# Constant matmuls between the weight turns of a macaron block, one Newton step on VectorE, and new orders

## The diff under test

TensorE gets a stage `warm`: a matmul of a constant (the negative identity, spread to 512 columns) whose result nobody reads. `warm:0` is fourteen of them, once the first block reciprocals are there; 18 more single ones stand between the other stages. The refinement of the first group's inverse deviation goes from GpSimd to VectorE (`rstd:0`). `ones` moves to GpSimd's start, and all four tables are written anew; below are TensorE's before the first `turn_h`, whole, and the starts of VectorE's and GpSimd's. Constants 13 to 17 stand in the attention, between `score:2` and `turn_q:12`, and `warm:18` at the very end.

```diff
 TENSOR_ORDER = """
-    w_turn:0 w_turn:1 w_sub:0 w_turn:2 w_turn:3 w_sub:1 w_turn:4 w_sub:2 w_turn:5 w_sub:3 w_sub:4 turn_x:0
-    w_turn:6 w_turn:7 turn_x:1 w_sub:5 w_sub:6 w_sub:7 gate_up_left:0 gate_up_right:0 turn_x:2 gate_up_left:1
-    w_turn:8 gate_up_right:1 w_turn:9 turn_x:3 w_sub:8 gate_up_left:2 w_turn:10 w_sub:9 gate_up_right:2 turn_x:4
-    w_sub:10 w_turn:11 gate_up_left:3 w_sub:11 gate_up_right:3 turn_x:5 turn_h:0 gate_up_left:4 h_sub:0
+    warm:0 w_turn:0 w_turn:1 w_turn:2 w_sub:0 w_sub:1 w_turn:3 warm:1 warm:2 warm:3 warm:4 w_sub:2 warm:5 warm:6
+    w_turn:4 warm:7 turn_x:0 warm:8 w_sub:3 warm:9 warm:10 w_turn:5 w_sub:4 w_turn:6 w_turn:7 warm:11 w_sub:5
+    w_sub:6 turn_x:1 gate_up_left:0 w_sub:7 gate_up_right:0 gate_up_left:1 w_turn:8 turn_x:2 gate_up_right:1
+    w_turn:9 w_sub:8 gate_up_left:2 w_sub:9 turn_x:3 w_turn:10 gate_up_right:2 w_turn:11 gate_up_left:3 w_sub:10
+    turn_x:4 w_sub:11 gate_up_right:3 turn_x:5 warm:12 turn_h:0 gate_up_left:4 h_sub:0 gate_up_right:4 turn_h:1
...
 VECTOR_ORDER = """
-    w_top:0 w_den:0 w_rs:0 w_top:1 w_den:1 w_grid_y:0 w_grid_y:1 w_grid_code:0 w_grid_code:1 w_rs:1 w_top:2
-    w_den:2 w_top:3 w_rs:2 w_grid_y:2 x_top:0 w_den:3 w_rs:3 x_den:0 w_grid_y:3 x_rc:0 w_top:4 w_grid_code:2
+    w_top:0 w_den:0 w_rs:0 w_top:1 w_den:1 w_grid_y:0 w_rs:1 w_grid_code:0 w_grid_y:1 rstd:0 w_top:2 w_top:3
+    w_den:2 w_grid_y:2 w_grid_code:1 w_rs:2 w_den:3 w_grid_y:3 x_top:0 x_den:0 w_grid_code:2 x_rc:0 w_rs:3
...
 GPSIMD_ORDER = """
-    consts:0 w_norm:0 power:0 w_norm:1 w_quant:0 w_norm:2 power:1 x_norm:0 w_quant:1 w_norm:3 w_quant:2
-    x_quant:0 w_quant:3 w_norm:4 x_norm:1 power:2 w_norm:5 x_quant:1 x_norm:2 w_quant:4 w_quant:5 h_norm:0
+    ones:0 consts:0 w_norm:0 power:0 w_norm:1 power:1 w_quant:0 w_norm:2 x_norm:0 w_quant:1 w_norm:3 w_quant:2
+    x_quant:0 w_norm:4 w_quant:3 x_norm:1 power:2 w_norm:5 x_quant:1 w_quant:4 x_norm:2 w_quant:5 h_norm:0
...
-    POOL_NEWTON = (0, 2)
+    POOL_NEWTON = (2,)
...
+            def warm(k):
+
+                if k == 0:
+                    pe.wait_ge(wsem["rs"], 1)
+                elif "turn_b" in held:
+                    pe.wait_ge(*held[("duo", 0, 0)])
+                bank = duo[0][:, 0, :] if "turn_b" in held else turn_b
+                for _ in range(14 if k == 0 else 1):
+                    pe.matmul(pieces(bank, HK), neg_ident[:, :],
+                              neg_ident[:, :].unsqueeze(1).broadcast_to([P, HK, P]), start=True, stop=True)
```

More of the change, by code:

```diff
@@ L34 @@
 TENSOR_ORDER = """
-    w_turn:0 w_turn:1 w_sub:0 w_turn:2 w_turn:3 w_sub:1 w_turn:4 w_sub:2 w_turn:5 w_sub:3 w_sub:4 turn_x:0
-    w_turn:6 w_turn:7 turn_x:1 w_sub:5 w_sub:6 w_sub:7 gate_up_left:0 gate_up_right:0 turn_x:2 gate_up_left:1
-    w_turn:8 gate_up_right:1 w_turn:9 turn_x:3 w_sub:8 gate_up_left:2 w_turn:10 w_sub:9 gate_up_right:2 turn_x:4
-    w_sub:10 w_turn:11 gate_up_left:3 w_sub:11 gate_up_right:3 turn_x:5 turn_h:0 gate_up_left:4 h_sub:0
-    gate_up_right:4 turn_h:1 down:0 h_sub:1 gate_up_left:5 turn_h:2 gate_up_right:5 h_sub:2 down:1 turn_h:3
@@ new lines @@
+    w_turn:4 warm:7 turn_x:0 warm:8 w_sub:3 warm:9 warm:10 w_turn:5 w_sub:4 w_turn:6 w_turn:7 warm:11 w_sub:5
+    w_sub:6 turn_x:1 gate_up_left:0 w_sub:7 gate_up_right:0 gate_up_left:1 w_turn:8 turn_x:2 gate_up_right:1
+    w_turn:9 w_sub:8 gate_up_left:2 w_sub:9 turn_x:3 w_turn:10 gate_up_right:2 w_turn:11 gate_up_left:3 w_sub:10
+    turn_x:4 w_sub:11 gate_up_right:3 turn_x:5 warm:12 turn_h:0 gate_up_left:4 h_sub:0 gate_up_right:4 turn_h:1
+    down:0 h_sub:1 gate_up_left:5 turn_h:2 gate_up_right:5 h_sub:2 down:1 turn_h:3 down:2 h_sub:3 turn_x:6
@@ new lines @@
+    down:3 gate_up_left:6 turn_x:7 gate_up_right:6 turn_h:4 gate_up_left:7 h_sub:4 turn_q:0 gate_up_right:7
+    turn_q:1 score:0 down:4 score:1 score:2 warm:13 turn_q:2 score:3 score:4 pv:0 score:5 turn_h:5 pv:1 pv:2
+    score:6 pv:3 turn_q:3 down:5 score:7 score:8 turn_o:0 turn_q:4 score:9 score:10 pv:4 score:11 turn_h:6
+    score:12 pv:5 pv:6 pv:7 turn_h:7 down:6 turn_q:5 down:7 score:13 turn_q:6 warm:14 score:14 score:15 pv:8
+    turn_o:1 turn_q:7 score:16 score:17 pv:9 score:18 score:19 warm:15 pv:10 pv:11 score:20 score:21 warm:16
@@ new lines @@
+    turn_q:8 score:22 pv:12 score:23 turn_q:9 turn_o:2 score:24 pv:13 pv:14 pv:15 score:25 score:26 turn_q:10
+    score:27 turn_o:3 pv:16 turn_q:11 score:28 score:29 pv:17 score:30 warm:17 turn_q:12 score:31 pv:18 score:32
+    pv:19 score:33 turn_q:13 score:34 score:35 pv:20 pv:21 turn_q:14 score:36 score:37 pv:22 turn_o:4 score:38
+    pv:23 score:39 turn_q:15 score:40 pv:24 score:41 score:42 pv:25 score:43 turn_o:5 score:44 pv:26 pv:27
+    score:45 score:46 turn_x:8 turn_o:6 score:47 pv:28 pv:29 pv:30 pv:31 gate_up_left:8 turn_o:7 turn_x:9
@@ new lines @@
+    gate_up_right:8 turn_x:10 gate_up_left:9 turn_x:11 gate_up_right:9 gate_up_left:10 gate_up_right:10
+    gate_up_left:11 gate_up_right:11 turn_h:8 turn_x:12 h_sub:8 turn_x:13 gate_up_right:12 gate_up_left:12
+    down:8 gate_up_left:13 turn_h:9 turn_x:14 gate_up_right:13 turn_x:15 h_sub:9 gate_up_left:14 turn_h:10
+    gate_up_right:14 h_sub:10 down:9 turn_h:11 gate_up_left:15 gate_up_right:15 h_sub:11 down:10 turn_h:12
+    down:11 turn_h:13 down:12 turn_h:14 down:13 turn_h:15 down:14 down:15 warm:18
@@ L55 @@
 """
 VECTOR_ORDER = """
-    w_top:0 w_den:0 w_rs:0 w_top:1 w_den:1 w_grid_y:0 w_grid_y:1 w_grid_code:0 w_grid_code:1 w_rs:1 w_top:2
-    w_den:2 w_top:3 w_rs:2 w_grid_y:2 x_top:0 w_den:3 w_rs:3 x_den:0 w_grid_y:3 x_rc:0 w_top:4 w_grid_code:2
-    w_grid_code:3 w_grid_y:4 w_grid_code:4 w_grid_y:5 x_ns:0 x_grid_y:0 x_grid_code:0 w_den:4 w_grid_code:5
-    w_rs:4 w_grid_y:6 w_top:5 w_den:5 w_grid_y:7 w_grid_code:6 x_top:1 w_grid_code:7 rstd:1 x_lo:0 x_den:1
-    x_rc:1 w_grid_y:8 x_ns:1 w_grid_code:8 x_grid_y:1 w_rs:5 x_grid_code:1 x_top:2 w_grid_y:9 x_den:2 x_lo:1
@@ L62 @@
[L62 to L86, removed]
@@ L87 @@
-    add_y:10 h_den:15 h_rs:15 h_grid_y:29 h_lo:12 h_grid_code:29 add_y:11 h_grid_y:30 h_grid_code:30 h_lo:13
-    h_grid_y:31 add_y:12 h_grid_code:31 h_lo:14 add_y:13 h_lo:15 add_y:14 add_y:15
+    w_top:0 w_den:0 w_rs:0 w_top:1 w_den:1 w_grid_y:0 w_rs:1 w_grid_code:0 w_grid_y:1 rstd:0 w_top:2 w_top:3
+    w_den:2 w_grid_y:2 w_grid_code:1 w_rs:2 w_den:3 w_grid_y:3 x_top:0 x_den:0 w_grid_code:2 x_rc:0 w_rs:3
+    w_grid_code:3 w_grid_y:4 w_grid_y:5 w_grid_code:4 w_top:4 x_ns:0 x_grid_y:0 w_den:4 x_grid_code:0
@@ new lines @@
+    w_grid_code:5 w_top:5 w_rs:4 w_grid_y:6 w_den:5 w_grid_y:7 w_grid_code:6 x_top:1 w_grid_code:7 rstd:1 w_rs:5
+    x_den:1 x_rc:1 w_grid_y:8 w_grid_code:8 x_ns:1 x_lo:0 x_grid_y:1 x_grid_code:1 w_grid_y:9 w_grid_code:9
+    mul_left:0 x_lo:1 w_grid_y:10 w_grid_code:10 x_top:2 x_den:2 x_rc:2 w_grid_y:11 mul_right:0 w_grid_code:11
+    h_top:0 x_lo:2 mul_left:1 h_den:0 h_rs:0 x_grid_y:2 mul_right:1 x_grid_code:2 h_top:1 mul_left:2 h_den:1
+    h_grid_y:0 x_ns:2 x_lo:3 h_grid_code:0 h_rs:1 h_grid_y:1 h_grid_code:1 mul_right:2 h_grid_y:2 x_lo:4
@@ new lines @@
+    h_grid_code:2 h_top:2 h_den:2 mul_left:3 h_rs:2 h_grid_y:3 h_grid_code:3 mul_right:3 h_grid_y:4 h_top:3
+    h_grid_code:4 h_den:3 h_rs:3 x_lo:5 h_grid_y:5 mul_left:4 x_top:3 mul_right:4 h_grid_code:5 h_grid_y:6
+    x_den:3 h_grid_code:6 x_ns:3 x_rc:3 h_grid_y:7 h_grid_code:7 add_y:0 h_top:4 x_grid_y:3 h_den:4 mul_left:5
+    x_grid_code:3 h_rs:4 add_y:1 h_grid_y:8 add_y:2 mul_right:5 h_grid_code:8 x_lo:6 h_top:5 h_den:5 h_grid_y:9
+    h_grid_code:9 add_y:3 attn_stats:0 h_rs:5 x_lo:7 mul_left:6 attn_rstd:0 ln_apply:0 mul_right:6 h_grid_y:10
@@ new lines @@
+    h_grid_code:10 q_parts:0 mul_left:7 h_top:6 mul_right:7 q_parts:1 h_den:6 h_rs:6 h_top:7 add_y:4 h_grid_y:11
+    h_grid_code:11 q_parts:2 h_grid_y:12 h_den:7 h_grid_code:12 h_rs:7 h_grid_y:13 h_lo:5 h_grid_code:13
+    o_copy:0 h_grid_y:14 q_parts:3 h_grid_code:14 add_y:5 rsum:0 h_grid_y:15 context:0 h_grid_code:15 q_parts:4
+    h_lo:6 o_copy:1 h_lo:7 add_y:6 q_parts:5 add_y:7 attn_stats:1 q_parts:6 attn_rstd:1 q_parts:7 ln_apply:1
+    rsum:1 o_copy:2 q_parts:8 context:1 rsum:2 q_parts:9 o_copy:3 context:2 q_parts:10 rsum:3 context:3
@@ new lines @@
+    q_parts:11 ln_stats:3 q_parts:12 o_copy:4 q_parts:13 rstd:3 x_top:4 q_parts:14 x_den:4 o_copy:5 x_rc:4
+    rsum:4 x_top:5 q_parts:15 x_den:5 context:4 x_grid_y:4 x_grid_code:4 x_ns:4 rsum:5 context:5 o_copy:6 x_rc:5
+    x_lo:8 rsum:6 x_ns:5 context:6 x_grid_y:5 o_copy:7 x_grid_code:5 rsum:7 context:7 x_lo:9 mul_left:8
+    ln_stats:4 x_lo:10 mul_right:8 h_top:8 mul_left:9 h_den:8 x_lo:11 h_rs:8 rstd:4 mul_right:9 h_grid_y:16
+    x_top:6 h_grid_code:16 x_den:6 mul_left:10 x_rc:6 h_grid_y:17 x_ns:6 h_grid_code:17 mul_right:10 x_top:7
@@ new lines @@
+    x_grid_y:6 x_den:7 x_grid_code:6 h_top:9 h_top:10 x_rc:7 mul_right:11 x_lo:12 h_den:9 h_den:10 mul_left:11
+    h_rs:9 x_grid_y:7 x_ns:7 h_rs:10 x_grid_code:7 x_lo:13 h_grid_y:18 h_grid_code:18 h_grid_y:19 mul_left:12
```

(59 more changed lines are left out.)

## What the kernel has to compute

```python
def fp4_quant_dequant(x):            # blocks of 16 along the last dim
    scale = max(max(|xb|) / 6, 1e-12)
    q = _GRID[searchsorted(_MID, |xb / scale|)] * sign(xb) * scale
def fp4_linear(x, w):
    return einsum('bsk,nk->bsn', fp4_quant_dequant(x), fp4_quant_dequant(w))
def ffn(x, w_gate, w_up, w_down):    # 256 -> 704 -> 256
    h = silu(fp4_linear(x, w_gate)) * fp4_linear(x, w_up)
    return fp4_linear(h, w_down)
def attention(x):                    # q = k = v = x, 16 heads of 16, causal, S = 512
    ...
x = x + 0.5 * ffn(layernorm(x))
x = x + attention(layernorm(x))
x = x + 0.5 * ffn(layernorm(x))      # x: (16, 512, 256) float32
```

## The kernel as it stood

| | |
|---|---|
| median of 3 runs | 224.93 us (223.85 to 225.72) |
| the profiled execution | 225.57 us, span of its slowest core (7) 223.8 us |
| spans of the 8 cores | 221.0 to 223.8 us |
| mean granted clock | 0.992 on cores 0, 5 and 7, 1.000 on the others |
| PE (TensorE matmul) busy | 184.4 us, 82% |
| DVE (VectorE) busy | 179.9 us, 80% |
| ACT (ScalarE) busy | 141.1 us, 63% |
| POOL (GpSimd) busy | 123.7 us, 55% |

### Its profile

One profiled execution on the slowest core, in us unless ns is written; L12 is line 12 of the kernel. 1 busy time (PEld: TensorE's weight loads), 2 busy tenths in 40 slices (PEclk: granted clock), 3 DMA queues, 4 the chain that ended last, 5 costly groups with the idle time before them and its releaser, 6 DMA issues. The chain is left out here.

```text
span 223.8 us, 4080 instructions; the slowest of 8 cores (221.0 to 223.8 us)
## 1 busy us (share of the span) xinstructions
PE 184.4 (82%) x1330; PEld 146.9 (66%) x1330; DVE 179.9 (80%) x465; ACT 141.1 (63%) x280; POOL 123.7 (55%) x156
## 2 busy tenths in 40 slices
PE   0014698999998889889988789979998979999994
PEld 0013377999997877455754345434697969999893
DVE  4399959888987699896589678996589998999951
ACT  4548997686665148968457788986654364764520
POOL 1669678647589410775226435658452584776530
PEclk9999999999999999999999999997999999999999
DMA  5950000000000000000000000000000000000111
GB/s 155 241 179 0 3 0 0 3 1 0 3 0 0 1 4 0 0 3 0 0 0 3 0 3 1 0 4 0 3 0 1 0 3 0 23 3 23 50 50 47
DMA packets 4037, 4.52 MB, mean 20 GB/s; under 512 B 304, under 2 KB 3760, under 8 KB 4016
## 3 DMA queue, kind: packets, MB, share of 16 engines
q1 hardware_dynamic: 4016, 4.26, 6.5%
HBM read 3.21 MB, written 1.05 MB: 19 GB/s over the span
## 5 line engine op out<-in xcount | busy, mean ns | idle before, releaser
L729 PE MATMUL duo<-gu_hi,xT_hi 128*128 128x352 f32 x128 | 43.0, 337 | 1.1 <-DVE hb L929 1.1
L660 ACT ACTIVATE prob<-duo 128x768 f32<-128x768 f32 (+1 forms) x48 | 40.3, 884 | 5.2 <-PE duo L795 4.8
L730 PE MATMUL duo<-gu_lo,xT_hi 128*128 128x352 f32 x128 | 41.4, 325 | 0.0
L502 POOL TENSOR_TENSOR hb<-hb,h_rs 128x704 f32<-128x704 f32 x16 | 22.2, 1390 | 28.9 <-DVE h_rs L947 28.8
L523 POOL TENSOR_SCALAR_AFFINE_SELECT prob<-prob 128x512 f32<-128x512 f32 x32 | 20.5, 651 | 29.5 <-ACT prob L660 29.2
L732 PE MATMUL duo<-gu_hi,xT_lo 128*128 128x352 f32 x128 | 31.2, 325 | 0.0
L630 ACT ACTIVATE mags<-hb 128x352 f32<-128x352 f32 x32 | 15.0, 469 | 20.5 <-DVE hb L956 14.2
L729 PEld LDWEIGHTS duo<-gu_hi,xT_hi 128*128 128x128 f32 x128 | 24.5, 191 | 2.3 <-issue 1.9
L765 PE MATMUL near<-dn_hi,hT_hi 128*128 128x256 f32 x80 | 23.3, 291 | 2.4 <-DVE xT_lo L923 1.0
L730 PEld LDWEIGHTS duo<-gu_lo,xT_hi 128*128 128x128 f32 x128 | 24.4, 191 | 0.0
L809 PE MATMUL near<-prob,vext 128*32 128x512 f32 (+3 forms) x256 | 22.2, 449 | 1.6 <-POOL prob L523 0.9
(11 more groups left out here) (127 smaller groups left out, 455.8 us busy)
## 6 DMA issues: line engine op xcount, KB each, us to landing
out<-x SPq DMA_DIRECT2D x8, 128.0 KB, 1.7
w_src<-in_L_ffn_w_down SPq DMA_DIRECT2D x2, 352.0 KB, 8.9
x<-in_L_attn_x SPq DMA_DIRECT2D x2, 256.0 KB, 5.7
x<-in_L_attn_x SPq DMA_DIRECT2D x1, 512.0 KB, 9.3
w_src<-in_L_ffn_w_gate SPq DMA_DIRECT2D x1, 384.0 KB, 3.2
...
```

Source lines behind the costliest of these rows:

```text
L502: pool.tensor_tensor(h, h, per_block(h_rs[:, i % 2, :], HB), ALU.mult).then_inc(q["h_norm"], 1)
L660: act.activation(prob[k][:, 2 * hp:2 * hp + 2, :], duo[hp][:, :, 0:width], ACT.Exp, scale=float(HD) ** -0.5).then_inc(at["probs"], 1)
L729: pe.matmul(o, hi[:, k, :], gu_hi[:, k, col:col + HALF], start=(k == 0), stop=False)
L730: pe.matmul(o, hi[:, k, :], gu_lo[:, k, col:col + HALF], start=False, stop=False)
```

## On the chip

The kernel now needs 3.0% more time.

The changed kernel takes 231.49 us (median of 6 runs, 231.22 to 232.46) against 224.98 us before: ratio 1.0303, 95% interval 1.0266 to 1.0339. It is slower by 3%.

What follows compares the result with a forecast made beforehand. It took TensorE's slow clock at the start, and its later fall, as the cost to cut: 224.9 - 1.6 - 0.8 + 0.4 + 0.6 = 223.5 us; predicted 223.4 us, range 219.5 to 226.5 us.

Steps and rivals of the forecast that it cites:

- seven constants of 512 columns inside the body, each 512/352 x 0.16 = 0.23 us ... I count 0.4 us.: TensorE, inside the body: seven constants cost 1.6 us if none falls into a wait; counted as 0.4 us lost.
- one term for a new order, at the start: VectorE's start: the Newton step ahead of the first weight's second rounding half delays TensorE's first turn; 0.6 us lost.
- the constants near the end of attention may spare part of it; I count 0.8 us.: TensorE, 150 to 165 us: granted clock falls to 0.89, worth 1.6 us; constants spare 0.8 us of it.
- from about 26 us on: TensorE's start: constants fill the gaps, so matmuls run at full pace from about 26 us.
- The 1.6 us that the sum gives for it: TensorE's start: gain from earlier full pace, 0.75 us at a turn and 0.8 us at the first matmuls.
- the long burst costs nothing: TensorE's start: the fillers of the long burst cost nothing, as TensorE waits there anyway.
- 0.6 us for the Newton step: VectorE's start: three steps and factors take about 1.2 us; 0.6 us counted, as TensorE's later stages absorb some.
- The other side as I named it, 227.7 us,: Whole kernel: VectorE's 1.2 us carried through, fillers cost 1.6 us, clock no sooner; slower by over 1% given 0.16.

## Afterwards

### Why the prediction was wrong

The prediction was 223.4 us, a small gain, with a range of 219.5 to 226.5 us. The kernel measured 231.49 against 224.98 us.

**The main cause.** The changed orders from the attention on, not the start, make the kernel slow. With the start as before and only the rest changed it took 231.45 us (ratio 1.0257); with only the start changed 226.64 us (ratio 1.0041). Three places in that rest lengthen the chain in which ScalarE's exponentials, TensorE's turns of queries and ScalarE's copies of them follow each other, each by about 1.1 us. At the first, a constant stands between the third score and the third turn of queries. At the second, ScalarE copies the values between its first exponentials instead of in its idle time. At the third, the last constant within the attention stands in front of the thirteenth turn of queries. The first two edits were made one at a time in the kernel before: they cost 0.8% (226.84 against 225.18 us) and 1.5% (228.55 against 225.18 us). The table, put together from the traces, has two distances in us, each from TensorE's start of one turn to the second event, over the 8 cores:

| | first turn of queries to ScalarE's copy of the third | twelfth turn to thirteenth |
|---|---|---|
| kernel before | 8.42 to 8.49 | 2.94 to 2.95 |
| only the start changed | 8.42 to 8.49 | 2.94 to 2.95 |
| kernel before with the first of these constants | 9.50 to 9.52, one core 10.05 | 2.94 to 2.95 |
| kernel before with the values moved | 9.48 to 9.49 | 2.94 to 2.95 |
| changed kernel without any constant | 9.48 | 2.97 to 2.98 |
| changed kernel without the first of these constants | 9.48 to 9.49 | 4.05 to 4.07 |
| changed kernel | 10.63 to 10.64 on three cores, 11.34 to 11.35 on five | 4.06 to 4.07 |

So either edit at the entry costs 1.1 us and both cost 2.2 us, and the constant in front of the thirteenth turn costs another 1.1 us wherever it stands. On core 0 of the changed kernel, whose clock did not fall in the attention, the span was 5.7 us over that of core 1 before (227.3 against 221.6 us): 1.9 us at the first turn of queries, 3.3 us at the three places, 0.5 us elsewhere. Falls of the granted clock come on top: two cores without one in the attention had spans of 227.3 and 227.4 us, the six others 228.1 to 229.5 us.

**Step that failed: "seven constants of 512 columns inside the body, each 512/352 x 0.16 = 0.23 us ... I count 0.4 us."** I priced constants by their columns. The price was a wait: the constant writes the first score bank, so it starts only when the exponential of the last score there has ended, and the next turn of queries stands behind it. TensorE waited 2.02 us at the constant in front of the third turn, ScalarE then 1.02 us for the turn; at the one in front of the thirteenth turn ScalarE waited another 1.03 us. The first alone, in the kernel before, moved the span of an undisturbed core from 221.6 to 222.7 us, and the time by 0.8%. The turn's own bank had been free since VectorE's step ended at 90.9 us, and the turn started at 94.8 us. The Trainium skill, page "TensorE: Matmul & The Clock Gate", section "Step-by-step: what each phase is for", says that matmuls stay in program order and only weight loads are pulled ahead; this trace agrees.

**Step that was missing: the orders themselves.** The sum had one term for a new order, at the start, and none for the attention. ScalarE's copy of the values, 1.05 us, ran in its idle time at 84.8 us before, and at 91.8 us between two exponentials after. Moving it and one 0.46 us step of ScalarE behind the second copy of queries, and nothing else, made 228.55 us. ScalarE's chain grew by 1.1 us of it; the rest came with falls of the clock, near 93 to 96 us on six cores and at 122 us on the other two.

**Step that failed in sign: "the constants near the end of attention may spare part of it; I count 0.8 us."** The fall that this was to spare, near 150 us, was there on 2 cores instead of 3. But the granted clock now fell to half near 93 to 96 us on 6 of 8 cores, which none did before. The idea was not wrong in itself: without any constant the changed orders took 234.15 us, and the clock fell near 129 us on 6 cores, where the changed kernel had no fall on any. Over the 8 cores of one execution the attention had 3 falls before, 16 with the changed orders without constants, and 8 with the constants: the waits that came with the new order brought on more than the constants spared. On the cores that kept their clock TensorE was busy 7.1 us of 90 to 100 us after, 8.3 us before.

**The start: right in the pace and in the size of the gain, wrong in the price of the order.** Full pace "from about 26 us on" held: the clock rose between 24.8 and 27.2 us on all cores, against 32.5 to 35.7 us before. The 1.6 us that the sum gives for it were of the right size: taking all constants out moved the first gate and up matmul by 0.9 us and the first turn of queries by 1.9 us. That the long burst costs nothing was not measured alone; TensorE does wait there. It shows no gain either. On core 4 all fourteen ran 0.44 us apart (1.2 GHz) and the clock rose at 12.1 us, on the others at 10.1 to 11.3 us, within the burst; in the idle time behind it (5.79 us on core 4) it fell again on all. The Trainium skill, the same page, section "Part 1: The HAM clock gate (the "warmup" mystery)", calls the throttled state the default, released by activity; the trace agrees: the clock rose in the burst, and the first turns behind the gap ran at a granted clock of 0.5.

**VectorE and the order at the start: right in sign, too small.** I counted 0.6 us for the Newton step, at most 1.2. The step and its factors took 1.5 us, and the order put two block maxima (1.8 us) ahead of the same rounding as well; the first turn came 2.7 us late. Without the constants the changed start was 3.5 us late at the first turn of queries (86.4 against 82.9 us), and with them still 1.6 us. Putting the step back on GpSimd and the rounding ahead of the maxima gained 2.0 us under the otherwise changed orders (middle executions of 228.75 and 230.71 us). In the kernel with the attention of before the whole changed start, early constants included, cost only 0.4%.

**The other side as I named it, 227.7 us,** was made of the same terms at their limits, so it could not reach 231.5 us. Its sum had no wait in it.

Still open: the constant at the third place was taken out only together with the others, and 0.5 us of the 5.7 us are not placed. The percentages of the single edits hold falls of the clock, which differ from execution to execution, so they need not add up to those of the changed rest. Why the clock of one core falls and that of its neighbour with the same work does not was not tested either.
